# A mixture-of-experts decoder layer: the routed tiles' rows and gated values turned by DMA instead of by TensorE

## The edit

In `experts`, for the routed tiles:

- x is scattered as fp16 high and low halves (made by GpSimd, `row_halves`) instead of fp32; the row in `xs` keeps its size.
- A tile's x is read from `xs` by a transposing DMA straight into the layout that the products want; the row number and weight come by a small DMA of their own (`row_of`). The PE transposes of x and the two splits from PSUM are gone.
- The gated values' high and low halves are turned by two transposing DMAs from SBUF to SBUF per tile. The ten PE transposes and the two copies from PSUM are gone.
- The down product of a tile comes two tiles behind its up products instead of one, with three buffers of turned values, two of gated values, and two PSUM banks for the result. The last two down products lie in the first two steps of the last shared group.
- The order of the scatters changes, with two sets of row buffers.

```diff
--- before.py
+++ after.py
@@ -44,6 +44,8 @@
...
 XR = 4
+HT = 3
+AHEAD = 3
 LOADS = 8
@@ -123,7 +125,7 @@
...
         wsh = sb("wsh", [P, NSH, 3, 2, PW], F16)
-        xin = sb("xin", [P, XR, RW])
+        row_of = sb("row_of", [P, TILES, 2])
         lg = sb("lg", [P, B, NE])
@@ -1237,11 +1239,15 @@
...
     xg_hi, xg_lo = sb("xg_hi", [P, EC, GT], F16), sb("xg_lo", [P, EC, GT], F16)
-    xr_hi, xr_lo = sb("xr_hi", [P, 2, EC, P], F16), sb("xr_lo", [P, 2, EC, P], F16)
+    hx = sb("hx", [P, 2 * 2 * I + XR * 2 * E], F16)
+    hs = hx[:, 0:2 * 2 * I].rearrange("p (k n) -> p k n", k=2)
+    xr = hx[:, 2 * 2 * I:].rearrange("p (k c n) -> p k c n", k=XR, n=P)
+    rows16 = hx[:, 0:2 * G * 2 * RW].rearrange("p (b c) -> p b c", c=2 * RW)
+    rows32 = hx[:, 0:2 * G * 2 * RW].bitcast(F32).rearrange("p (b c) -> p b c", c=RW)
+    ht = x_row[:, 0:2 * G, :].rearrange("p b c -> p (b c)").bitcast(F16)[:, 0:HT * 2 * I].rearrange(
+        "p (k c n) -> p k c n", k=HT, n=P)
     th = sb("th", [P, 2, GT])
     ht_hi, ht_lo = sb("ht_hi", [P, 2, GT], F16), sb("ht_lo", [P, 2, GT], F16)
-    hs = sb("hs", [P, 2, I], F16)
-    ht = sb("ht", [P, IC, 2, P], F16)
     y_sb = sb("y_sb", [P, 2, E])
@@ -1281,10 +1287,16 @@
...
-    yr = ps[:, 4, 0:E]
-    htp = [ps[:, 5 + 2 * k, :].bitcast(F16)[:, 0:(c1 - c0) * 2 * P] for k, (c0, c1) in enumerate(HALVES)]
-    xrp = ps[:, 6, 0:E]
+    def yr(n):
+        return ps[:, 4 + n % 2, 0:E]
+    def turned(j, r):
+        half = int(j >= HALVES[1][0])
+        c0, c1 = HALVES[half]
+        return 2 * c0 + r * (c1 - c0) + j - c0
     rank, total = ps[:, 7, 0:BE], ps[:, 7, 256:256 + BE]
@@ -1293,12 +1305,13 @@
...
     f_gT, f_ghi, f_glo = sem("f_gT"), sem("f_ghi"), sem("f_glo")
-    f_xin = [sem(f"f_xin{k}") for k in range(XR)]
-    f_xT, f_xhi, f_xlo = sem("f_xT"), sem("f_xhi"), sem("f_xlo")
+    f_x = [sem(f"f_x{k}") for k in range(XR)]
+    f_row = [sem(f"f_row{k}") for k in range(XR)]
+    f_rhi, f_rlo = sem("f_rhi"), sem("f_rlo")
     f_up = sem("f_up")
...
     f_hhi, f_hlo = sem("f_hhi"), sem("f_hlo")
-    f_hT, f_hTin = sem("f_hT"), [sem("f_hTin0"), sem("f_hTin1")]
+    f_hT = [[sem(f"f_hT{half}{k}") for k in range(2)] for half in range(2)]
     f_gdown, f_gy = sem("f_gdown"), sem("f_gy")
@@ -1330,6 +1343,7 @@
...
             xsv = xs.rearrange("(n p) c -> n p c", p=P)
+            xs16 = xs.bitcast(F16)
             rows = acc[P:P + T, :].rearrange("(b p) c -> p b c", p=P)
@@ -1350,20 +1364,35 @@
...
             def load_tile(n):
-                if n < XR:
+                if n >= XR:
+                    sp.wait_ge(f_up, HR + 2 * (n - XR) + 2)
+                sp.dma_start_transpose(out=xr[:, n % XR, :, :], in_=xs16[n * P:(n + 1) * P, 0:2 * E]
+                                       ).then_inc(f_x[n % XR], 16)
+                sp.dma_start(row_of[:, n, :], xsv[n][:, E:E + 2]).then_inc(f_row[n % XR], 16)
+            def turn_hidden(n, half):
+                c0, c1 = HALVES[half]
+                sp.wait_ge(f_hlo, HR + 2 * n + half + 1)
+                if half == 0:
                     if n == 0:
-                        for g in range(NG):
-                            sp.wait_ge(f_scat[g], 16 * TOPK * G)
-                else:
-                    sp.wait_ge(f_acc, 16 * (n - XR + 1))
-                sp.dma_start(xin[:, n % XR, :], xsv[n]).then_inc(f_xin[n % XR], 16)
-            for n in range(XR):
+                        sp.wait_ge(f_init, 16 * NG)
+                    elif n >= HT:
+                        sp.wait_ge(f_down, n - HT + 1)
+                sp.dma_start_transpose(out=ht[:, n % HT, 2 * c0:2 * c1, :], in_=hs[:, n % 2, 2 * c0 * P:2 * c1 * P]
+                                       ).then_inc(f_hT[half][n % 2], 16)
+            for g in range(NG):
+                sp.wait_ge(f_scat[g], 16 * TOPK * G)
+            for n in range(AHEAD):
                 load_tile(n)
             first_sum(EG - 1)
-            for n in range(XR, TILES):
-                load_tile(n)
+            for n in range(TILES):
+                turn_hidden(n, 0)
+                turn_hidden(n, 1)
+                if n + AHEAD < TILES:
+                    load_tile(n + AHEAD)
             sp.wait_ge(f_acc, 16 * TILES)
@@ -1377,22 +1406,46 @@
...
             pool.memset(mh[:], -0.5).then_inc(c_mh, 1)
+            def row_halves(g, nth):
+                r, b = slice(G * (g % 2), G * (g % 2) + G), slice(G * g, G * g + G)
+                if g >= 2:
+                    pool.wait_ge(f_scat[g - 2], 16 * TOPK * G)
+                pool.tensor_copy(rows16[:, r, 0:E], x_all[:, b, :]).then_inc(f_rhi, 1)
+                pool.tensor_copy(rows32[:, r, E:E + 1].bitcast(U32), x_row[:, b, E:E + 1].bitcast(U32)).then_inc(f_rlo, 1)
+                pool.wait_ge(f_rhi, nth + 1)
+                pool.tensor_tensor(rows16[:, r, E:2 * E], x_all[:, b, :], rows16[:, r, 0:E], ALU.subtract
+                                   ).then_inc(f_rlo, 1)
+            def scatter(g, k, nth):
+                r = G * (g % 2)
+                if k:
+                    pool.wait_ge(f_scat[g], 16 * G)
+                pool.tensor_copy(rows32[:, r:r + G, E + 1], wgt[k][:, G * g:G * g + G]).then_inc(f_wcol, 1)
+                pool.wait_ge(f_wcol, nth + 1)
+                for b in range(G):
+                    pool.indirect_dma_start(xs, bass.IndirectOffsetOnAxis(ap=sl[k][:, G * g + b:G * g + b + 1], axis=0),
+                                            rows32[:, r + b, :], None).then_inc(f_scat[g], 16)
+            row_halves(1, 0)
             pool.wait_ge(f_wgt, TOPK)
             pool.wait_ge(f_slots, TOPK)
-            def scatter(g, k, nth):
-                bs = slice(G * g, G * g + G)
-                if k:
-                    pool.wait_ge(f_scat[g], 16 * G)
-                pool.tensor_copy(x_row[:, bs, E + 1], wgt[k][:, bs]).then_inc(f_wcol, 1)
-                pool.wait_ge(f_wcol, nth + 1)
-                for b in range(G * g, G * g + G):
-                    pool.indirect_dma_start(xs, bass.IndirectOffsetOnAxis(ap=sl[k][:, b:b + 1], axis=0),
-                                            x_row[:, b, :], None).then_inc(f_scat[g], 16)
-            for nth, (g, k) in enumerate(((0, 0), (1, 0), (0, 1), (2, 0), (1, 1), (3, 0), (2, 1), (3, 1))):
-                scatter(g, k, nth)
+            row_halves(0, 1)
+            pool.wait_ge(f_rlo, 4)
+            scatter(0, 0, 0)
+            scatter(1, 0, 1)
+            scatter(0, 1, 2)
+            scatter(1, 1, 3)
+            row_halves(2, 2)
+            pool.wait_ge(f_rlo, 6)
+            scatter(2, 0, 4)
+            row_halves(3, 3)
+            pool.wait_ge(f_rlo, 8)
+            scatter(3, 0, 5)
+            scatter(2, 1, 6)
+            scatter(3, 1, 7)
@@ -1401,7 +1454,7 @@
...
                     pool.wait_ge(f_init, 16 * NG)
-                row = xin[:, n % XR, E:E + 1].bitcast(U32)
+                row = row_of[:, n, 0:1].bitcast(U32)
                 pool.indirect_dma_start(acc, bass.IndirectOffsetOnAxis(ap=row, axis=0), y_sb[:, n % 2, :], None,
@@ -1467,15 +1520,11 @@
...
                 act.wait_ge(f_down, n + 1)
+                act.wait_ge(f_row[n % XR], 16 * (n // XR + 1))
                 if n >= 2:
                     act.wait_ge(f_acc, 16 * (n - 1))
-                act.activation(y_sb[:, n % 2, :], yr, ACT.Copy, scale=xin[:, n % XR, E + 1:E + 2]).then_inc(f_y, 1)
-            def x_high(n, k):
-                act.wait_ge(f_xT, n + 1)
-                act.activation(xr_hi[:, k % 2, :, :].rearrange("p c n -> p (c n)"), xrp,
-                               ACT.Copy).then_inc(f_xhi, 1)
+                act.activation(y_sb[:, n % 2, :], yr(n), ACT.Copy, scale=row_of[:, n, 1:2]).then_inc(f_y, 1)
@@ -1486,8 +1535,8 @@
...
                     hidden_high(HL + s, s, ht_hi[:, s % 2, 0:GT])
-                    if s == 0:
-                        y_out(TILES - 1)
+                    if s < 2:
+                        y_out(TILES - 2 + s)
                     k = s - NORM_FROM
@@ -1497,16 +1546,12 @@
...
                     silu(HR + 2 * n + half, half, (c1 - c0) * P)
-                    if half == 0 and k < TILES - 1:
-                        x_high(n + 1, k + 1)
-                    hidden_high(HR + 2 * n + half, half, hs[:, 0, c0 * P:c1 * P])
-                if n:
-                    y_out(n - 1)
-                act.wait_ge(f_hT, 2 * n + 1)
-                act.activation(ht[:, 0:HALVES[0][1], :, :].rearrange("p j r n -> p (j r n)"), htp[0],
-                               ACT.Copy).then_inc(f_hTin[0], 1)
-            x_high(0, 0)
+                    if n >= 2:
+                        act.wait_ge(f_hT[half][n % 2], 16 * (n // 2))
+                    hidden_high(HR + 2 * n + half, half, hs[:, n % 2, 2 * c0 * P:(c0 + c1) * P])
+                if n >= 2:
+                    y_out(n - 2)
             routed_tiles(act, unit)
@@ -1673,34 +1718,16 @@
...
-            def x_low(n, k):
-                dve.wait_ge(f_xhi, n + 1)
```

(77 more changed lines are left out.)

## What the kernel has to compute

```python
E, TOPK, H, I, NSH = (8, 2, 256, 640, 2)
xt = x.reshape(-1, h)                      # 2048 rows of 256
scores = jax.nn.sigmoid(jnp.einsum('th,eh->te', xt, w_router))
topk_w, topk_i = jax.lax.top_k(scores, TOPK)
topk_w = topk_w / jnp.sum(topk_w, axis=-1, keepdims=True)
comb = comb.at[jnp.arange(T)[:, None], topk_i].add(topk_w)
gate = jax.nn.silu(jnp.einsum('th,eih->tei', xt, wg))
up = jnp.einsum('th,eih->tei', xt, wu)
expert_out = jnp.einsum('tei,ehi->teh', gate * up, wd)
out = jnp.einsum('te,teh->th', comb, expert_out)
sgate = jax.nn.silu(jnp.einsum('th,jih->tji', xt, sg))
sup = jnp.einsum('th,jih->tji', xt, su)
out = out + jnp.einsum('tji,jhi->th', sgate * sup, sd)
x = _layernorm(x + out)
```

## Where the time went without the edit

| | before |
|---|---|
| time, median of 3 runs (lowest, highest) | 826.72 us (823.91, 830.41) |
| span of the profiled execution | 822.2 us |
| PE busy | 754.9 us (92%) |
| PE weight loads (overlap PE) | 497.1 us (60%) |
| DVE busy | 520.6 us (63%) |
| ACT busy | 489.4 us (60%) |
| POOL busy | 310.4 us (38%) |
| DMA moved | 59.38 MB, mean 72 GB/s |

### One profiled run, no edit

One profiled execution on the slowest core, in us unless ns is written; L12 is line 12 of the kernel. 1 busy time (PEld: TensorE's weight loads), 2 busy tenths in 40 slices (PEclk: granted clock), 3 DMA queues, 4 the chain that ended last, 5 costly groups with the idle time before them and its releaser, 6 DMA issues. The chain is left out here.

```text
span 822.2 us, 19613 instructions
## 1 busy us (share of the span) xinstructions
PE 754.9 (92%) x7442; PEld 497.1 (60%) x7442; DVE 520.6 (63%) x1191; ACT 489.4 (60%) x914; POOL 310.4 (38%) x480
## 2 busy tenths in 40 slices
PE   6888999999999999998789899989999999999993
PEld 4454555555555555554546455667887878878652
DVE  3347688888888888875469775754444444444353
ACT  2345677777777877774345554545555556555343
POOL 3124345555555555554201871003232232232222
PEclk9998899999999999999999999999999999999997
DMA  4333121323132332100035774412332332323321
GB/s 126 92 78 47 33 46 47 78 48 78 46 80 46 78 47 47 28 14 14 2 107 162 232 247 149 162 56 40 52 46 47 47 49 50 47 46 46 66 96 64
DMA packets 72264, 59.38 MB, mean 72 GB/s; under 512 B 43248, under 2 KB 67056, under 8 KB 72176
## 3 DMA queue, kind: packets, MB, share of 16 engines
q1 hardware_dynamic: 65024, 48.79, 23.7%
q0 software_dynamic: 7152, 9.34, 6.9%
HBM read 31.04 MB, written 18.68 MB: 60 GB/s over the span
## 5 line engine op out<-in xcount | busy, mean ns | idle before, releaser
L1405 POOL DMA_INDIRECT acc<-y_sb,xin x39 | 60.5, 1552 | 216.5 <-ACT y_sb L1473 216.5
L1726 PE MATMUL ps<-wr,xr_hi 128*128 x624 | 129.3, 299 | 0.0
L1444 ACT ACTIVATE th<-ps 128x384 f32<-128x384 f32 (+1 forms) x118 | 58.0, 491 | 109.9 <-PE ps L1726 105.0
L1726 PE MATMUL ps<-xg_hi,wsh 128*128 128x512 f16 x320 | 102.7, 383 | 4.8 <-DVE xg_lo L1591 4.8
L707 DVE TENSOR_REDUCE a_qs<-ps 128x4 f16<-128x512 f32 x128 | 84.8, 688 | 18.1 <-PE ps L968 18.0
L707 DVE TENSOR_REDUCE c_qs<-ps 128x4 f16<-128x512 f32 x128 | 84.3, 694 | 16.2 <-PE ps L968 14.9
L1726 PE MATMUL ps<-wr,xr_lo 128*128 x312 | 93.4, 299 | 0.0
L551 ACT ACTIVATE a_pt<-ps 128x512 f32<-128x512 f32 x128 | 74.8, 596 | 26.0 <-PE ps L985 23.2
L1598 DVE SCALAR_TENSOR_TENSOR th<-th,ps 128x384 f32<-128x384 f32 (+1 forms) x118 | 65.3, 553 | 34.2 <-ACT th L1444 34.1
L551 ACT ACTIVATE c_pt<-ps 128x512 f32<-128x512 f32 x128 | 69.8, 602 | 18.2 <-PE ps L985 17.6
L1685 DVE COPY ht<-ps 128x512 f16<-128x512 f16 x39 | 16.6, 425 | 93.7 <-PE ps L1805 93.7
(11 more groups left out here) (207 smaller groups left out, 1689.8 us busy)
## 6 DMA issues: line engine op xcount, KB each, us to landing
wst<-in_wx SPq DMA_DIRECT2D x30, 640.0 KB, 4.7
xs<-zero SPq DMA_DIRECT2D x13, 387.0 KB, 4.6
xin<-xs SPq DMA_DIRECT2D x39, 129.0 KB, 2.1
acc<-x_row SPq DMA_DIRECT2D x4, 512.0 KB, 4.1
x_row<-acc SPq DMA_DIRECT2D x8, 256.0 KB, 5.0
out<-x_row SPq DMA_DIRECT2D x8, 256.0 KB, 2.1
x_row<-in_x SPq DMA_DIRECT2D x1, 1536.0 KB, 8.7
wst<-in_wqkvT SPq DMA_DIRECT2D x1, 768.0 KB, 5.0
```

What stands on the lines that cost most here:

```text
L1405: pool.indirect_dma_start(acc, bass.IndirectOffsetOnAxis(ap=row, axis=0), y_sb[:, n % 2, :], None, compute_op=ALU.add).then_inc(f_acc, 16)
L1444: act.activation(th[:, k % 2, 0:n], gate[:, k % 2, 0:n], ACT.Silu, scale=1.0 / WSCALE).then_inc(f_th, 1)
L1726: ins = pe.matmul(o, l[x], r[y], start=(first and n == 0), stop=(last and n == m - 1), skip_group_check=not (first and last))
```

## Expected

TensorE was taken to bound the routed tiles; removing its transposes saves 30.7 us, less 5 us for scatter-adds and a longer tail, so 826.7 - 25.7 = 801 us, 8 times in 10 between 792 and 819.

## Timing with the edit

Run time went down by 3.4%.

The changed kernel takes 798.43 us (median of 4 runs, 796.9 to 799.88) against 826.83 us (823.91 to 830.41): ratio 0.9659, 95% interval 0.9627 to 0.9691, so 28.4 us less. Each time given is the median of all timed runs of a kernel, while a ratio and its interval leave out its slow runs, those over 1.5% above its fastest. The profiled execution of the kernel before has a span of 822.2 us, that of the changed one 798.0 us, 24.2 us less. A timed run is some 2 us longer than its span (799.88 against 798.0 us in the changed kernel), so the profiled execution before took about 824 us, near the fast end of its kernel, and the profiled one of the changed kernel is the slowest of its four runs. The traces therefore explain 24.2 us, and the other 4.2 us lie in the spread between executions of one kernel.

A forecast was written before the change was run, and what follows sets the result against it.

The forecast's parts named there:

- 30.7 us of TensorE transposes: Routed tiles: PE transposes of gated values and x rows lie on the chain, 0.79 us for each of 39 tiles.
- The latency: Routed tiles: the transposing DMA, landing 3.4 us after issue, is covered because down products come two tiles behind.
- GpSimd's extra work: Before the routed tiles: extra splitting fits between last scatter (497 us) and first tile load (533 us), costing nothing.
- The 5 us taken back: Routed tiles and last group: 5 of 30.7 us lost to slower scatter-adds and a longer tail of down products.
- the forecast's mechanism: Routed tiles: serial scatter-adds, 4.0 us each, slow beside transposes; at 5 us or more they set pace through two result buffers.
- About 4 us of DMA in a tile: Routed tiles: transposes, row-number load and scatter-add need about 4 us of a 4.89 us tile, fitting closely.
- The strongest way to a slower kernel: Routed tiles: transposes take 4.6 us beside 1.5 us of other DMA, about 6.1 us a tile, 843 us; slower 0.09.

## Looking back

### Why the prediction was right, and where its steps missed

The forecast was 801 us (792 to 819), from 30.7 us of TensorE transposes off the path, less 5 us for slower scatter-adds and a longer end. The time is 798.43 us, 28.4 us less than before.

**The main cause: TensorE's own time.** The forecast said that in the routed tiles TensorE is the bound (busy 40.00 of 40 us at full granted clock) and that twelve transposes cost it 0.79 us of each tile. A tile went from 5.68 to 4.90 us, 0.78 us less, and 39 times 0.78 is 30.4 us. With twelve idle transposes put back on TensorE, and nothing else changed, the kernel took 829.16 us, level with the kernel before (ratio 1.0013, 0.9979 to 1.0046). So the gain is TensorE's time, to within the 4 us of that interval, and not ScalarE's or VectorE's: their copies had gone in that kernel as well.

**The latency was covered by the second tile, but not always.** The forecast said in half a sentence that it is covered, and this is a condition of the whole. With the down products one tile behind instead of two, the kernel took 826.76 us (one run), with TensorE standing 1.93 us ahead of the down products of a tile: on average a tile took 5.6 us, so the waits, with some 3 us of lower clock behind them, cost about what the transposes used to. In the changed kernel itself two tiles hide most turns (issue to landing 3.4 us by median), but not all, as told below.

**GpSimd's extra work was not free: a step that failed.** The forecast said that splitting x into halves has the time between the last scatter and the first load of a tile, and costs nothing. The scatters did end in time, but the work slowed another engine. Beside GpSimd's 2.52 us subtraction a VectorE weight split took 2.68 us instead of 0.82, and beside a 2.06 us one a VectorE subtraction took 2.70 us instead of 0.69. VectorE is on the path there, since TensorE waits for its low halves, and the first routed product came at 549.54 us instead of 545.19. With the subtraction left out it came at 544.95 us. This cost some 4.4 us, by the traces. Some 1.7 us of them are TensorE's clock: after it had stood for 2.71 us until 480.95 us, waiting for the stretched subtraction, its granted clock was 0.83 from 480 to 490 us, against 1.00 there without GpSimd's subtraction. The size varies between executions: in the six traces of kernels with this subtraction the first routed product came 99.3 to 105.7 us after GpSimd's first cast, in the one without it 97.0 us. The timed runs couldn't tell the cost apart (ratio 0.9624, 0.9576 to 0.9672, against 0.9659). The Trainium skill, page "SBUF — State Buffer", section "SBUF: two separate sides", says that VectorE and GpSimd share one pair of ports which an instruction holds exclusively and for its whole length, and that a VectorE instruction with two SBUF inputs takes part in this. The trace agrees: both VectorE instructions, stretched to 2.68 and 2.70 us, read two SBUF operands.

**The 5 us taken back: near in size, but the wait inside the tiles was mostly another.** The forecast took them for scatter-adds that slow down beside the transposes and hold the tiles through the two result buffers, and for a longer end. In the tiles, the periods over 4.90 us add up to 2.0 us. But 1.3 us of them lie in three tiles in which TensorE stood ahead of a down product for turned values. The longest such wait:

```profile
619.44 0.73 PE L1753 MATMUL ps<-wr,x_row 128*128 x5 [0.47 <-issue]
```

The second turn of the tile that this product belongs to, issued at 613.86 us, took 5.4 us to land, where the median is 3.4, and landed 0.2 us before this product. In the other two tiles (products at 584.48 and 654.15 us) the second turn landed 0.2 us ahead of the product as well, and nowhere else was it so close. So what came late there was the turning, not the adds. Only the other 0.7 us, after 720 us, fit the forecast's mechanism: they begin where ScalarE waited 2.83 us for an add, until 723.00, before it could take the result out. These are the pieces of the chain of waits in that part of the changed kernel (start, length, what):

```profile
700.70 3.99 DMA acc<-y_sb,row_of
...
705.42 6.54 DMA acc<-y_sb,row_of
...
712.69 3.89 DMA acc<-y_sb,row_of
...
717.31 5.58 DMA acc<-y_sb,row_of
```

An add takes 3.9 to 6.5 us, where 4.0 us had been read before. In the end the adds do cost: the chain of waits runs through one add after another from 733.59 to 759.97 us, where the sums are read back, and TensorE stands 1.44 us (until 765.89) for the work that follows. With one turn for both halves of a tile this gap is absent, and the stretch after the routed tiles is 46.0 us instead of 47.6. So adds, turns and end cost 2.0 + 1.4 = 3.4 us in place of the forecast 5, and GpSimd, which had been put at nothing, 4.4 us. The kernel before had small waits of its own, 1.8 us of TensorE's in all (0.88, 0.22 and 0.68), which went. 30.4 + 1.8 - 3.4 - 4.4 is 24.4 us, near the 24.2 us of the traces. That the forecast of 25.7 us less stands so close is in part luck: it took 1.6 us too much for the adds and the end and left out 4.4 us for GpSimd and 1.8 us on the other side. By the timed runs it was 28.4 us, and which of the terms makes the 4.2 us more is open.

**DMA: about right in its sum, blind to its issue.** About 4 us of DMA in a tile were forecast; 0.85 to 0.90 of 4.90 us, 4.2 to 4.4 us, was measured. What the forecast left out is that each transposing DMA holds SyncE's queue for about 1.3 us at any of the sizes here (512 to 1280 columns), so that a tile of the changed kernel takes 4.55 us of issues, and more when one is held up: from 565 to 730 us the queue paused only once for more than 0.2 us. With one more turn of 768 columns a tile the kernel took 855.05 us, at 5.93 us of issues a tile; with the same DMA work in one issue less it took 818.59 us. And with one turn for both halves, and nothing added, TensorE had no gap from 600 to 720 us and the routed tiles took 2.05 us less in the trace (the time, 800.02 us at a ratio of 0.9615, 0.9517 to 0.9714, was inconclusive). Two limits stand just behind TensorE here: issuing at 4.55 us and the DMA engines at 4.3 us of a tile of 4.90. The strongest way to a slower kernel that the forecast named, 6.1 us of DMA a tile and 843 us, needed transposes at 1.8 times the engine time; it wasn't there.

### What to carry to other kernels

Where TensorE has no gaps, its transposes cost their full time, and DMA can do them if the consumer is moved far enough behind the producer: one tile of distance brought nothing here (826.76 us, one run), two brought 28 us. Before moving work to another resource, sum up three things for a tile of the new loop: that resource's busy time, the time its issuing engine needs for every DMA at the measured price of an issue, and the waits of a serial chain (here the adds). And work on an idle engine isn't free just because its own result is in time: see which instructions of a busy engine run beside it, and whether that engine is on the path.

### What the runs showed of the hardware

- An issue of a transposing DMA took 1.24 to 1.38 us on SyncE's queue (medians) for 512, 768, 1024 or 1280 columns of 128 rows; the small plain load of row numbers took 0.58 us, the plain load of a tile in the kernel before 0.32 us. One large turn (1.34 us) was cheaper to issue than two small ones (2.5 us).
- Transposing traffic fills the DMA engines early. They stood at a share of 0.98 to 1.05 with 143 to 152 GB/s in all, scatter-adds included, and the turn of 256 KB in the attention part took 1.3 to 1.6 us of all engines, 160 to 200 GB/s. The Trainium skill, page "Advanced Engine Details and Errata", section "X-Bar Transpose (TRN2)", expects 350 to 400 GB/s; the measurement decides for tiles of this size.
- An elementwise GpSimd instruction with two SBUF inputs stretched a VectorE one beside it from 0.82 to 2.68 us and from 0.69 to 2.70 us, nearly for its own whole length. GpSimd's casts and copies with one input did so too: beside a cast and a copy (1.05 and 0.80 us) a VectorE split took 2.10 us instead of 0.82.
- A wait of TensorE can cost more than its length: behind the 2.71 us gap the granted clock was 0.83 for 10 us (1.7 us lost), and with the down products one tile behind, 24 up products took 4.57 us instead of 3.42 behind a gap of 1.93 us. Not every gap did this: behind one of 1.90 us, until 548.22 us, the clock stayed at 1.00 (548 to 560 us).
